# Sorted steps of two graph layers: fixed order with constant places plus 448 further steps, and the gathered rows summed between two pairs of steps

## The chip, the cores and the metric

The kernel runs on one core of a Trainium2 chip. The metric is device time in microseconds (us) for one execution of the whole program, as the median of several runs.

## The reference, cut to what matters

There are 6250 nodes with 64 features and 200,000 edges `(src, dst)`, sorted by `dst`. Four graph layers follow each other, each with a residual and a layer norm ahead of it. Layers 0 and 2 compute something for each edge (an attention score; a small network on both ends and the edge's attributes). Layers 1 and 3 only sum rows of a table over the edges:

```python
# layer 1: msg = xw[src] * norm[:, None];  out = segment_sum(msg, dst)
# layer 3: h = embeddings * out_deg**-0.5
#          agg = segment_sum(h[src], dst);  return agg * in_deg**-0.5
```

The factors of `src` are multiplied into the table first, so what is left is `sums[dst] += table[src]` for all edges. The change is about this sum. Layer 1 also counts how often each node is a source, which layer 3 needs.

## The kernel before, in words

Nodes lie in 49 tiles of 128. Edges lie in 1563 chunks of 128. In layers 1 and 3 (called n = 1 and n = 3 in the code) the table exists twice: as rows in HBM, and as `split[n]` in SBUF, where each of the 49 tiles holds its 64 features as three bf16 pieces, 192 columns. The sums of all nodes stay in seven banks of PSUM (`sums_at`), 64 columns a tile, over the whole layer.

An edge is summed in one of two ways.

**Gathered chunks.** For most chunks, GpSimd issues one indirect DMA a chunk (`edge_pool`, L449), which fetches the 128 source rows. A group is four chunks. For a group VectorE builds a one-hot of the destinations (`one_hot`, L496), ScalarE copies the next indices (`next_indices`, L462) once a ring place has landed, and TensorE does 12 matmuls of 64 columns (`add_rows`, L558), at places that it loads into four registers first. The ring holds four groups: GpSimd waits for `idx` of the place and for `agg`, the sum of the group that had it. There are 76 x 4 = 304 groups.

**Sorted steps.** The last 400 chunks are sorted during layer 0 by source tile, and within it by destination, into rows of 128 slots. Nothing is gathered for them. A step is one source tile against one block of 256 destinations. VectorE builds two one-hots for four steps at a time (`oh_ss`, L640, and `oh_sd`, L642). For a pair of steps TensorE does two matmuls of 256 columns into PSUM bank 7 (L609): each result counts, for each of 128 sources and 256 destinations, the edges between them. ScalarE copies the bank to SBUF as bf16 (`blk`, L485), and 12 matmuls of 64 columns (`add_blocks`, L573) multiply these counts with the source tile's three pieces and add them into `sums_at`. Bank 7 is one buffer: the next pair's matmuls wait for `took`, which the copy of this pair raises. `blk` has two halves, and the 12 matmuls of a pair are issued behind the next pair's two.

There are 1672 steps. Which tile and which block a step has depends on the data, so it is looked up: TensorE loads the places from a table (`step_places`), four or eight values at a time, and ScalarE loads the tiles (`take_tiles`) and copies each step's 192 columns out of `split[n]` into `tile_rows` (L483), two copies a pair, after a wait for `used`.

One loop turn holds eight groups, and each group is followed by one or two quads of steps, in the pattern `QUADS = (2, 1, 1, 2, 1, 1, 2, 1)`, 11 quads, 22 pairs in all. There are 38 turns, thus 836 pairs a layer. In layer 1 each group is followed by one or two counts of sources (`count_sources`, L583, four matmuls of 49 columns each, with two one-hots, L505 and L506), 12 a turn. TensorE's order in a turn is, for each group: load four places, 12 matmuls of the gathered rows; the counts; load the step places; then pair after pair.

The tables of the steps are worked out by VectorE, TensorE and ScalarE between the rounds of layer 0 (`map_rows`, `map_tiles`, `map_starts`, then `mark_steps` and `map_block` for four blocks of 418 steps), stored to HBM and loaded again ahead of layers 1 and 3.

Of the kernel before, what the change touches and what calls it, by code (L numbers as in the profile page):

```python
# [16 lines left out]
ALU = mybir.AluOpType  # L17
# [49 lines left out]
SSTEPS = WINDOWS * SLOTS + TILES * (SUPERS - 1)  # L67
PROUNDS = 76
PSTEPS = PROUNDS * U * R
TURN = 2  # L70
TURNS = PROUNDS // TURN
SG = 4
QUADS = (2, 1, 1, 2, 1, 1, 2, 1)
Q0 = [sum(QUADS[:n]) for n in range(len(QUADS) + 1)]
QPT = Q0[-1]
BPT = QPT * SG // 2
SPT = QPT * SG
SROW = SSTEPS + 6
XGROUPS = TURN * R // 2
XCOLS = TURNS * XGROUPS * U  # L80
SRC_SLOTS = 6
SRC_GROUPS = TURN * R + XGROUPS
SPARE_TILE = TILES + 1
SBLK, NSB = SSTEPS // 4, 4
# [12 lines left out]
assert SPT * TURNS == SSTEPS == SBLK * NSB and BPT % 2 == 0 and len(QUADS) == TURN * R and PROUNDS % TURN == 0  # L97
assert PSTEPS >= NP + TILES - 1 and XCOLS >= NS and SBLK <= 512 and SSTEPS < 2048 and 2 * 2 * P <= 512
# [7 lines left out]
def build_gnn(nc, x, src, dst, attr, wq, bq, wk, bk, wv, bv, wo, bo, wf, bf, gamma, beta,  # L106
              w_gcn, b_gcn, w1t, b1, w2, b2, wiht, whht, bih, bhh, out):
    with ExitStack() as ctx:
# [14 lines left out]
        lo_d, dl_d, offs_d = dram("lo_d", [P, SSTEPS], BF16), dram("dl_d", [P, SSTEPS], BF16), dram("offs_d", [2, SROW], I16)  # L123
# [71 lines left out]
        frow, fend, fnear, low_d, steps_in, mcol, back = (keep([NBLK]) for _ in range(7))  # L195
        frow_i, near_i = keep([NBLK], I32), keep([NBLK], I32)
        cnt16, tile_row = keep([NBLK], BF16), keep([NBLK])
        first_p, cap, scale_o, shift_o, rcol = keep([1]), keep([1]), keep([1]), keep([NSB]), keep([2])
        iota_s = keep([SBLK])
# [15 lines left out]
        dl_st, lo_st, offs_st = third_use([SSTEPS], BF16), third_use([SSTEPS], BF16), third_use([SROW], I16, 33)  # L215
        masks = [third_use([NBLK, SBLK], BF16, HALF) for _ in range(2)]
        loT, lowT, relT, farT = (third_use([NBLK, P], BF16, HALF) for _ in range(4))
        rowsT = third_use([2, NBLK * 33], BF16, HALF)
        iota_n, srow = third_use([SBLK]), third_use([SBLK], F32, 33)
# [6 lines left out]
        offs, prow = tables_use([2 * SROW], I16, 1), tables_use([PSTEPS], I16, 1)  # L226
# [45 lines left out]
        posf = keep([SBLK], F32, 33)  # L272
# [191 lines left out]
        def take_tiles(act, n, at, count):  # L464

            return nc.values_load_multi_w_load_instructions(
                offs[0:1, bass.ds(at + SROW, count)], engines=(mybir.EngineType.Activation,), min_val=0, max_val=(TILES - 1) * PIECES * D,
                skip_runtime_bounds_check_because="tiles are counted from none to all")[1]
# [93 lines left out]
        def step_places(at, count):  # L562

            return nc.values_load_multi_w_load_instructions(
                offs[0:1, bass.ds(at, count)], engines=(mybir.EngineType.PE,), min_val=0, max_val=(SUPERS - 1) * SUPER // P * D,
                skip_runtime_bounds_check_because="blocks are clamped where they are mapped")[1]

        def add_blocks(pe, n, b, to):
# [17 lines left out]

        def linear_pe(pe, n):

            s = L[n]
            pe.wait_ge(s_smap, 64 * (n // 2 + 1))  # L590
            with pe.Fori(0, TURNS) as i:
                order = 0
                for k, quads in enumerate(QUADS):
                    g = i * TURN * R + k
                    add_rows(pe, n, g, i * TURN + k // R, k % R)
                    if n == 1:
                        for _ in range(1 + k % 2):
                            count_sources(pe, n, i, order)
                            order += 1
                    to = step_places(i * SPT + Q0[k] * SG, quads * SG)  # L600
                    for j in range(quads):
                        c = Q0[k] + j
                        ss, sd = oh_ss[:, c % 2, :].rearrange("p (n u) -> p n u", u=SG), oh_sd[:, c % 2, :].rearrange("p (n u) -> p n u", u=SG)
                        pe.wait_ge(s["steps"], i * QPT + c + 1)
                        for m in range(SG // 2):
                            b = c * SG // 2 + m
                            pe.wait_ge(s["took"], i * BPT + b + 1)
                            for e in range(2):
                                mm = nc.tensor.matmul(ps[:, 7, e * SUPER:(e + 1) * SUPER], ss[:, :, 2 * m + e], sd[:, :, 2 * m + e],  # L609
                                                      start=True, stop=True)  # L610
                            mm.then_inc(s["made"], 1)
                            add_blocks(pe, n, b - 1, to[j * SG + 2 * m:j * SG + 2 * m + 2])
            to = step_places(SSTEPS, 2)
            pe.wait_ge(s["took"], TURNS * BPT + 1)
            add_blocks(pe, n, BPT - 1, to)

        def step_constants(dve, n):
# [5 lines left out]
            v.memset(tile_rows[:, :, :], 0.0).then_inc(s["used"], 1)  # L623
            v.memset(blk[:, :, :], 0.0).then_inc(s["took"], 1)
            dve.wait_ge(s["took"], 1)

        def linear_dve(dve, n):
# [3 lines left out]
            with dve.Fori(0, TURNS) as i:  # L631
                order = 0
                for k, quads in enumerate(QUADS):
                    g = i * TURN * R + k
                    dve.wait_ge(s["agg"], g + 1)
                    one_hot(dve, n, i * TURN + k // R, k % R)
                    for c in range(Q0[k], Q0[k + 1]):
                        at = bass.ds(i * SPT + c * SG, SG)
                        dve.wait_ge(s["made"], i * BPT + max(SG, c * SG // 2 + 2))
# [1202 lines left out]
```

## Time and profile before

| | us |
|---|---|
| median of 3 runs | 8712.33 (8709.35 to 8712.66) |
| profiled execution | 8719.15 |
| its span | 8717.4 |
| TensorE busy | 6711.1 |
| GpSimd busy | 5583.3 |
| VectorE busy | 3707.4 |
| ScalarE busy | 3084.5 |
| mean granted clock of TensorE, share of full speed | 0.538 |

The span runs from the first to the last recorded instruction; the rest of the profiled execution lies around it. The layers follow one another: 0 up to about 2400 us, 1 from about 2460 to 4486, 2 up to about 6600, and 3 from about 6750 to 8702. Busy time is a union of an engine's instructions, and register loads, branches and waits are not in it.

### The profile page before, as it was taken

To read this page: it belongs to the slowest core of one execution; us is meant where nothing else is said; L and a number is where in the kernel's file an instruction comes from. 1 tells how busy PE (TensorE), PEld (TensorE's weight loads), DVE (VectorE), ACT (ScalarE), POOL (GpSimd) and SP (SyncE) were. 2 spreads that over 40 slices of the span, in tenths; PEclk is the share of its full clock that TensorE was granted. 3 is DMA by queue.
4 is the path that set the end of the run, shared out by engine and by line. 5 is a ranking of instruction groups with operands and counts; after the bars stand their busy time and mean duration, and the time that the engine had idled before them with its cause. 6 is when DMAs were issued, how large, how long until landed. Compare 5 with 4: busy or idle time off the path is not lost.

```text
span 8717.4 us, 203994 instructions
## 1 busy us (share of the span) xinstructions
PE 6711.1 (77%) x51932; PEld 5824.6 (67%) x51937; DVE 3707.4 (43%) x10335; ACT 3084.5 (35%) x8720; POOL 5583.3 (64%) x5699
## 2 busy tenths in 40 slices
PE   6777888888666666666669999999996666666666
PEld 5777888887655555555559999999995444444444
DVE  5577666666643333333343333333333222222222
ACT  2111111111145455555532222222222555555554
POOL 3777777777445555555537777777771666666665
PEclk7555555555555555555555555555555555565555
DMA  2222222222111111111112222222221111111111
GB/s 67 63 62 61 60 60 59 60 59 60 48 36 29 30 30 29 30 30 30 29 25 40 40 39 39 40 39 40 39 39 23 33 31 31 31 30 31 31 30 33
DMA packets 458078, 351.91 MB, mean 40 GB/s; under 512 B 356002, under 2 KB 364453, under 8 KB 456393
## 3 DMA queue, kind: packets, MB, share of 16 engines
q0 software_dynamic: 182080, 280.47, 14.5%
q1 hardware_dynamic: 275945, 70.81, 3.9%
q8 instruction: 24, 0.39, 0.0%
q14 instruction: 29, 0.24, 0.0%
HBM read 338.68 MB, written 39.31 MB: 43 GB/s over the span
## 4 chain that ended last, share of the span: by engine, by line
PE 43%; issue 23%; DMA 13%; DVE 9%; POOL 6%; DVEq 2%; ACT 2%; ACTq 0%; POOLq 0%; SPq 0%
PE ps L609 12%; PE ps L573 11%; DMA gat<-rows,idx 8%; POOL gat L449 6%; PE ps L558 5%; PE ps L713 5%; DMA gat<-kv_rows,idx 5%; PE ps L685 3%; PE ps L1200 2%; PE ps L397 2%; DVE prod L1772 1%; DVE acc L526 1%; DVEq L526 1%; PE ps L583 1%; PE ps L701 1%
## 5 line engine op out<-in xcount | busy, mean ns | idle before, releaser
L449 POOL DMA_INDIRECT gat<-rows,idx x4048 | 3928.2, 970 | 2434.0 <-issue 1141.8
L449 POOL DMA_INDIRECT gat<-kv_rows,idx x1616 | 1626.7, 1007 | 572.0 <-issue 470.1
L609 PE MATMUL ps<-acc 128*128 128x256 bf16 x3344 | 1055.2, 407 | 827.0 <-issue 775.1
L713 PEld LDWEIGHTS ps<-qy,oht 128*128 128x128 f32 x6464 | 1522.0, 332 | 79.9 <-issue 3.9
L685 PE MATMUL ps<-msg,oh 128*128 128x69 f32 (+1 forms) x6480 | 1506.8, 412 | 4.8 <-DVE msg L1473 2.7
L640 DVE TENSOR_TENSOR acc<-acc 128x512 bf16<-128x512 bf16 x836 | 359.5, 430 | 2695.0 <-PE ps L609 2695.0
L713 PE MATMUL ps<-qy,oht 128*128 x6464 | 1483.4, 411 | 1.6 <-ACT oht L1045 0.9
L573 PEld LDWEIGHTS ps<-acc 128*128 128x128 bf16 x20088 | 1274.9, 127 | 304.0 <-issue 0.6
L685 PEld LDWEIGHTS ps<-msg,oh 128*128 128x128 f32 x6480 | 1473.6, 332 | 5.8 <-DVE msg L1473 2.9
L485 ACT CAST acc<-ps 128x512 bf16<-128x512 f32 x1672 | 979.0, 586 | 1211.6 <-PE ps L609 1208.8
L573 PE MATMUL ps<-acc 128*128 128x64 bf16 x20088 | 1331.7, 236 | 0.3
L609 PEld LDWEIGHTS ps<-acc 128*128 128x128 bf16 x3344 | 252.5, 125 | 1079.7 <-issue 862.4
L558 PE MATMUL ps<-gat,oh 128*128 128x64 bf16 x7296 | 474.8, 232 | 557.2 <-issue 489.1
L558 PEld LDWEIGHTS ps<-gat,oh 128*128 128x128 bf16 x7296 | 387.9, 126 | 648.3 <-issue 648.3
L526 DVE TENSOR_TENSOR acc<-acc,ps 128x69 f32 (+1 forms) x3248 | 693.0, 222 | 118.6 <-issue 19.9
L701 PE MATMUL ps<-identb,oh 128*128 128x128 bf16 x3240 | 503.9, 311 | 279.5 <-DVE oh L492 271.2
L1063 ACT COPY oht<-ps 128x512 f32<-128x512 f32 x404 | 236.4, 585 | 1208.5 <-PE ps L701 1208.5
L1772 DVE TENSOR_TENSOR prod<-ps,gat 128x256 f32<-128x256 f32 x404 | 171.6, 425 | 1147.7 <-DMA gat<-rows,idx 1089.1
L483 ACT COPY acc<-acc 128x192 bf16 x1672 | 506.0, 349 | 360.4 <-issue 285.6
L483 ACT COPY acc<-qy 128x192 bf16 x1672 | 505.7, 349 | 360.7 <-issue 286.3
L492 DVE TENSOR_TENSOR oh<-iota,dloc 128x512 f32<-128x512 f32 x810 | 558.1, 689 | 93.8 <-issue 65.1
L701 PEld LDWEIGHTS ps<-identb,oh 128*128 128x128 bf16 x3240 | 376.7, 154 | 331.2 <-DVE oh L492 313.5
(352 smaller groups left out, 5636.0 us busy)
## 6 DMA issues: line engine op xcount, KB each, us to landing
gat<-rows,idx POOLq DMA_INDIRECT x4048
att<-attr_s SPq DMA_DIRECT2D x1620, 16.0 KB
gat<-kv_rows,idx POOLq DMA_INDIRECT x1616
attr_s<-in_edge_attr SPq DMA_DIRECT2D x100, 250.0 KB
kv_rows<-stage SPq DMA_DIRECT2D x1, 1792.0 KB, 8.1
kv_rows<-stage SPq DMA_DIRECT2D x1, 1344.0 KB, 6.7
rows<-acc SPq DMA_DIRECT2D x1, 1344.0 KB, 6.3
rows<-qy SPq DMA_DIRECT2D x1, 1344.0 KB, 6.3
```

Source lines behind the costliest of these rows:

```text
L449: nc.gpsimd.indirect_dma_start(to[:, k, u, 0:width], None, table, bass.IndirectOffsetOnAxis(ap=idx[:, k, u:u + 1], axis=0)).then_inc(s["la ...
L483: nc.scalar.copy(tile_rows[:, b % 2, e * wide:(e + 1) * wide], rows_of[:, bass.ds(tiles[2 * m + e], wide)])
L485: nc.scalar.copy(blk[:, b % 2, :], ps[:, 7, :]).then_inc(s["took"], 1)
L492: ins = nc.vector.tensor_tensor(oh[:, kk, :, :], iota[:, :].unsqueeze(1).to_broadcast([P, U, P]), dloc[:, bass.ds(at, U)].unsqueeze(2).to_ ...
L526: ins = nc.vector.tensor_tensor(a, a, ps[:, 4 + bank, u * width:(u + 1) * width], ALU.add)
L558: mm = nc.tensor.matmul(to, ohp[:, k, :, u], gatp[:, k, u, m * D:(m + 1) * D], start=False, stop=False, skip_group_check=True)
L573: mm = nc.tensor.matmul(sums_at[:, bass.ds(to[e] + half * D, D)], blk[:, b % 2, e * SUPER + half * P:e * SUPER + (half + 1) * P], tile_row ...
L609: mm = nc.tensor.matmul(ps[:, 7, e * SUPER:(e + 1) * SUPER], ss[:, :, 2 * m + e], sd[:, :, 2 * m + e], start=True, stop=True)
L640: v.tensor_tensor(oh_ss[:, c % 2, :].rearrange("p (n u) -> p n u", u=SG), iota8[:, 0:P, :], lo_s[:, at].unsqueeze(1).to_broadcast([P, P, S ...
L685: mm = nc.tensor.matmul(ps[:, 4 + k % 2, u * width:(u + 1) * width], oh[:, k, u, :], rhs(u), start=True, stop=True)
L701: mm = nc.tensor.matmul(ps[:, b, u * P:(u + 1) * P], ohv[:, kk, u, :, 1], identb[:, :], start=True, stop=True)
L713: mm = nc.tensor.matmul(ps[:, 2 + b, u * D:(u + 1) * D], oht[:, b, u, :], qf[:, bass.ds(places[u] * D, D)], start=first is None, stop=True ...
```

## The change

**Order of the steps.** There are now 7 turns of 44 groups (308 groups in 77 rounds of four). A turn has seven source tiles of its own and 7 x 25 + 1 = 176 own steps: for each tile all 25 blocks of destinations, whether edges fall there or not, and one empty step. Tile and block of an own step are constants but for the turn number. TensorE therefore reads the tile's rows straight from `split[n]`, at an address that it works out from the loop's register, and adds into a constant place. What doesn't fit the fixed order (a row of slots that begins in a block where the tile already has a row) goes to 448 further steps, 64 a turn, with looked-up places, with `take_tiles` and the copies to `tile_rows` as before. In all 1680 steps, 840 pairs, 420 quads.

**Order on TensorE.** Each group has one own quad, and 16 of the 44 groups of a turn have a quad of further steps as well. The group's gathered rows are summed between the two pairs of its own quad, behind the 12 matmuls of the previous pair. The last pair's 12 matmuls are issued at the end of each turn. TensorE waits once more ahead of the loop, for the split rows (`s_stage`).

**Counting sources.** 60 counts for 44 groups (16 second ones, all in groups without further steps), 420 in the layer where there were 456.

**Tables.** Four blocks of 308 own steps and one of 448 further ones; only the last has places and tiles. One more segment of layer 0's loop. `map_starts` works out the fixed places.

```diff
-QUADS = (2, 1, 1, 2, 1, 1, 2, 1)
+TURNS = 7
+TURN_TILES = TILES // TURNS
+OWN = TURN_TILES * SUPERS + 1
+MORE = 64
+GROUPS = TURN * R
+MORE_AT = spread(MORE // SG, GROUPS)
...
 def take_blocks(act, n):
...
+            def take(i, b):
+                act.wait_ge(s["made"], i * BPT + (SG + b + 1))
+                nc.scalar.copy(blk[:, b % 2, :], ps[:, 7, :]).then_inc(s["took"], 1)
+
             with act.Fori(0, TURNS) as i:
-                for k, quads in enumerate(QUADS):
+                d = 0
+                for k in range(GROUPS):
                     next_indices(act, n, i * TURN + k // R, k % R)
-                    tiles = take_tiles(act, n, i * SPT + (Q0[k] * SG + 2), quads * SG)
-                    for m in range(quads * SG // 2):
-                        b = Q0[k] * SG // 2 + m
-                        act.wait_ge(s["used"], i * BPT + b + 1)
-                        for e in range(2):
-                            nc.scalar.copy(tile_rows[:, b % 2, e * wide:(e + 1) * wide], rows_of[:, bass.ds(tiles[2 * m + e], wide)])
-                        act.wait_ge(s["made"], i * BPT + (SG + b + 1))
-                        nc.scalar.copy(blk[:, b % 2, :], ps[:, 7, :]).then_inc(s["took"], 1)
+                    for m in range(SG // 2):
+                        take(i, Q0[k] * SG // 2 + m)
+                    if MORE_AT[k]:
+                        tiles = take_tiles(act, i * MORE + d * 2)
+                        for m in range(SG // 2):
+                            act.wait_ge(s["used"], i * (MORE // 2) + d + 1)
+                            for e in range(2):
+                                nc.scalar.copy(tile_rows[:, d % 2, e * wide:(e + 1) * wide], rows_of[:, bass.ds(tiles[2 * m + e], wide)])
+                            take(i, (Q0[k] + 1) * SG // 2 + m)
+                            d += 1
...
+        def block_product(n, at, rows_of, b, e):
+
+            for half in range(2):
+                to = sums_at[:, bass.ds(at + half * D, D)]
+                for m in range(PIECES):
+                    mm = nc.tensor.matmul(to, blk[:, b % 2, e * SUPER + half * P:e * SUPER + (half + 1) * P], rows_of(m), start=False, stop=False,
+                                          skip_group_check=True)
+            return mm
+
+        def add_own_blocks(n, b, i, c, m):
+
+            flat_rows = split[n].rearrange("p t c -> p (t c)")
             for e in range(2):
-                for half in range(2):
-                    for m in range(PIECES):
-                        mm = nc.tensor.matmul(sums_at[:, bass.ds(to[e] + half * D, D)],
-                                              blk[:, b % 2, e * SUPER + half * P:e * SUPER + (half + 1) * P],
-                                              tile_rows[:, b % 2, (e * PIECES + m) * D:(e * PIECES + m + 1) * D], start=False, stop=False,
-                                              skip_group_check=True)
+                step = min(c * SG + 2 * m + e, OWN - 2)
+                t, to = step // SUPERS, step % SUPERS
+                block_product(n, to * 2 * D, lambda p: flat_rows[:, bass.ds(i * (TURN_TILES * PIECES * D) + (t * PIECES + p) * D, D)], b, e)
+
+        def add_more_blocks(n, b, d, places):
+
+            for e in range(2):
+                mm = block_product(n, places[e], lambda p: tile_rows[:, d % 2, (e * PIECES + p) * D:(e * PIECES + p + 1) * D], b, e)
             mm.then_inc(L[n]["used"], 1)
...
+        def count_blocks(pe, n, i, c, before_last, between=None):
...
+            pe.wait_ge(s["steps"], i * QPT + c + 1)
+            for m in range(SG // 2):
+                pe.wait_ge(s["took"], i * BPT + (c * SG // 2 + m + 1))
+                for e in range(2):
+                    mm = nc.tensor.matmul(ps[:, 7, e * SUPER:(e + 1) * SUPER], ss[:, :, 2 * m + e], sd[:, :, 2 * m + e], start=True, stop=True)
+                mm.then_inc(s["made"], 1)
+                summing[m]()
+                if between is not None and m == 0:
+                    between()
...
             with pe.Fori(0, TURNS) as i:
-                order = 0
-                for k, quads in enumerate(QUADS):
-                    g = i * TURN * R + k
-                    add_rows(pe, n, g, i * TURN + k // R, k % R)
+                order, d, last = 0, 0, lambda: None
+                for k in range(GROUPS):
+                    g, b = i * GROUPS + k, Q0[k] * SG // 2
+
+                    def gathered():
+                        add_rows(pe, n, g, i * TURN + k // R, k % R)
+
+                    own = [(lambda b=b + m, k=k, m=m: add_own_blocks(n, b, i, k, m)) for m in range(SG // 2)]
+                    count_blocks(pe, n, i, Q0[k], [last, own[0]], gathered)
+                    last = own[1]
                     if n == 1:
-                        for _ in range(1 + k % 2):
+                        for _ in range(1 + EXTRA_AT[k]):
                             count_sources(pe, n, i, order)
                             order += 1
...
+                    if MORE_AT[k]:
+                        to, b = step_places(i * MORE + d * 2), b + SG // 2
+                        more = [(lambda b=b + m, d=d + m, to=to[2 * m:2 * m + 2]: add_more_blocks(n, b, d, to)) for m in range(SG // 2)]
+                        count_blocks(pe, n, i, Q0[k] + 1, [last, more[0]])
+                        last, d = more[1], d + SG // 2
+                pe.wait_ge(s["took"], i * BPT + (BPT + 1))
+                last()
```

VectorE's loop (`linear_dve`) keeps its order: the group's one-hot, the own quad's two one-hots, those of a further quad where there is one, the one-hots of the counts.

## Rows read from the trace of the kernel before

**Rows 1.** Page, parts 1 and 2: busy us (share) xinstructions; tenths in 40 slices.

```profile
PE 6711.1 (77%) x51932; PEld 5824.6 (67%) x51937; DVE 3707.4 (43%) x10335; ACT 3084.5 (35%) x8720; POOL 5583.3 (64%) x5699
...
PE   6777888888666666666669999999996666666666
...
PEclk7555555555555555555555555555555555565555
```

**Rows 2.** Stretches of layer 1 and layer 3: busy of each engine, clock, DMA.

```profile
2461.00:4486.00 2025.00, 1373.52 (x17165) 1043.63 (x17166) 759.18 (x2044) 1019.47 (x2811) 1186.87 (x1211) 0.57 0.14 30
6752.00:8702.00 1950.00, 1281.48 (x15365) 957.86 (x15367) 525.62 (x1134) 1019.65 (x2812) 1208.02 (x1212) 0.56 0.15 31
```

**Rows 3.** Chain that ended last, within layer 3: start us, us, what.

```profile
7509.70 1.86 issue
...
7521.76 1.21 issue
...
7536.55 0.83 PE ps L558 x12
7537.37 0.91 issue
7538.29 0.63 PE ps L609 x2
7538.92 0.64 PE ps L573 x12
...
7540.87 0.71 issue
```

**Rows 4.** Timeline of layer 3: start us, us, engine line op [idle before <-releaser].

```profile
7531.55 0.66 PE L558 MATMUL ps<-gat,oh 128*128 128x64 bf16 x12 [0.68 <-issue]
...
7536.53 0.61 ACT L483 COPY acc<-qy 128x192 bf16 x2 [0.59 <-issue]
...
7538.74 0.82 PE L573 MATMUL ps<-acc 128*128 128x64 bf16 x12
7538.95 0.58 ACT L485 CAST acc<-ps 128x512 bf16<-128x512 f32 x1 [1.82 <-PE ps L609]
...
7539.59 0.15 PEld L609 LDWEIGHTS ps<-acc 128*128 128x128 bf16 x2 [0.19 <-ACT acc L485]
```

**Rows 5.** Lines L573 and L558: register operations on TensorE's queue, min/median/max ns.

```profile
L573 PEldq FUSED_REGOPS  x6696: 37/44/56, 2464.1 to 8701.3; - x197
...
L558 PEldq FUSED_REGOPS  x2432: 37/37/42, 2461.2 to 8696.9; - x188
```

**Rows 6.** Line L483: ScalarE's copies in layers 1 and 3, first to last start.

```profile
L483 ACT COPY acc<-acc x1672: 345/351/357, 2463.5 to 4485.8; 128x192 bf16 x186
L483 ACT COPY acc<-qy x1672: 345/351/357, 6755.4 to 8700.0; 128x192 bf16 x186
```

**Rows 7.** Groups by line, 3000 to 4000 (first) and 7000 to 8000: gathers.

```profile
L449 POOL DMA_INDIRECT gat<-rows,idx x601 | 588.4, 979 | 412.2 <-PE ps L558 209.9 <-issue 201.9 <-ACT idx L462 0.3
...
L449 POOL DMA_INDIRECT gat<-rows,idx x623 | 622.0, 998 | 378.6 <-PE ps L558 193.7 <-issue 184.3 <-ACT idx L462 0.6
```

**Rows 8.** Timeline of layer 3: two gathers and VectorE beside the second.

```profile
7512.99 0.94 POOL L449 DMA_INDIRECT gat<-rows,idx  x1 [0.30 <-issue]
...
7513.99 0.69 DVE L642 TENSOR_TENSOR acc<-acc 128x1024 bf16<-128x1024 bf16 x1
...
7514.24 1.25 POOL L449 DMA_INDIRECT gat<-rows,idx  x1 [0.30 <-issue]
```

**Rows 9.** Chain that ended last, within layer 1, at the counts of sources.

```profile
3503.97 0.17 PE ps L583 x4
...
3509.11 0.38 PE ps L583 x8
```

**Rows 10.** Groups by line, VectorE, 1900 to 2300 (maps of layer 0).

```profile
L1651 DVE SCALAR_TENSOR_TENSOR stage<-h,stage 124x418 bf16<-124x418 f32 x16 | 9.4, 649 | 0.1
...
L1644 DVE TENSOR_SCALAR h<-h 124x4 f32<-124x4 f32 x4 | 0.7, 170 | 0.1
```

More of the change, by code:

```diff
@@ L66 @@
 SUPERS = (TILES + 1) // 2
-SSTEPS = WINDOWS * SLOTS + TILES * (SUPERS - 1)
-PROUNDS = 76
+TURNS = 7
+TURN_TILES = TILES // TURNS
+OWN = TURN_TILES * SUPERS + 1
+MORE = 64
+NOWN, NMORE = TURNS * OWN, TURNS * MORE
+SSTEPS = NOWN + NMORE
+PROUNDS = 77
 PSTEPS = PROUNDS * U * R
-TURN = 2
-TURNS = PROUNDS // TURN
+TURN = PROUNDS // TURNS
+GROUPS = TURN * R
 SG = 4
-QUADS = (2, 1, 1, 2, 1, 1, 2, 1)
-Q0 = [sum(QUADS[:n]) for n in range(len(QUADS) + 1)]
-QPT = Q0[-1]
+spread = lambda n, of: [(j + 1) * n // of > j * n // of for j in range(of)]
+MORE_AT = spread(MORE // SG, GROUPS)
+XGROUPS = 16
+LESS = spread(XGROUPS, GROUPS - MORE // SG)
+EXTRA_AT = [not MORE_AT[k] and LESS[k - sum(MORE_AT[:k])] for k in range(GROUPS)]
+QPT = GROUPS + MORE // SG
+Q0 = [k + sum(MORE_AT[:k]) for k in range(GROUPS + 1)]
 BPT = QPT * SG // 2
-SPT = QPT * SG
-SROW = SSTEPS + 6
-XGROUPS = TURN * R // 2
 XCOLS = TURNS * XGROUPS * U
 SRC_SLOTS = 6
-SRC_GROUPS = TURN * R + XGROUPS
+SRC_GROUPS = GROUPS + XGROUPS
 SPARE_TILE = TILES + 1
-SBLK, NSB = SSTEPS // 4, 4
+SBLK, NSB = NOWN // 4, 5
+BLOCKS = [(m * SBLK, SBLK) for m in range(NSB - 1)] + [(NOWN, NMORE)]
 TPR = 3
@@ L214, in build_gnn @@
         third_use = region(stage_all)
[L215 to L219, printed above, removed]
+        dl_st, lo_st, offs_st = third_use([SSTEPS], BF16), third_use([SSTEPS], BF16), third_use([NMORE], I16, 33)
+        masks = [third_use([NBLK, NMORE], BF16, HALF) for _ in range(2)]
+        third_use([NMORE])
+        loT, lowT, relT, farT, relmT = (third_use([NBLK, P], BF16, HALF) for _ in range(5))
+        rowsT = third_use([NBLK * 33], BF16, HALF)
+        iota_n = third_use([SBLK])
         scratch = region(stage_all)
@@ L596, in linear_pe @@
                     if n == 1:
-                        for _ in range(1 + k % 2):
+                        for _ in range(1 + EXTRA_AT[k]):
                             count_sources(pe, n, i, order)
                             order += 1
[L600 to L612, printed above, removed]
@@ L1209, in map_steps @@
             def map_steps(m):
-                mask = masks[m % 2]
+                mask, width, own = masks[m % 2], BLOCKS[m][1], m < NSB - 1
                 pe.wait_ge(s_given, m + 3)
@@ L1621, in map_starts @@
-            def map_starts():
+                v.tensor_reduce(on(tile_row), spare_f[:, :, 0:TILES], AX.X, ALU.add)
+                v.memset(on(first_of), 0.0)
+                link(v.memset(fell[:, :], 0.0))
+                link(v.tensor_reduce(first_of[0:HALF, 0:NBLK // 2], spare_f[:, 0:NBLK // 2, P // 2:P // 2 + TILES], AX.X, ALU.max))
+                link(v.tensor_tensor(on(more), on(mcol), on(first_of), ALU.is_gt))
+                v.tensor_copy(on(cnt16), on(more)).then_inc(s_given, 1)
@@ new lines, in map_starts @@
+                link(v.tensor_tensor(on(more_end), on(more_end), totals, ALU.subtract))
+                link(v.tensor_tensor(on(more_at), on(more_end), sums, ALU.add))
+                link(v.tensor_tensor(on(more_end), on(more_at), on(more), ALU.add))
+            def mark_steps(m):
+                own, width = m < NSB - 1, BLOCKS[m][1]
+                begin, end = (frow, fend) if own else (more_at, more_end)
+                v.tensor_scalar(on(mcol), on(begin), -float(m * SBLK if own else 0), None, ALU.add)
+                link(v.tensor_scalar(on(back), on(end), -float(m * SBLK if own else 0), None, ALU.add))
+                mask, seen = masks[m % 2], iota_s[0:HALF, 0:width]
@@ new lines, in map_block @@
+                cols = slice(first, first + width)
+                dve.wait_ge(s_summed, m + 3)
+                if m < NSB - 1:
+                    v.scalar_tensor_tensor(dl_st[:, cols], ps[:, 7, 0:SBLK], -float(SUPER * first), iota_n, ALU.add, ALU.add).then_inc(s_mapped, 1)
+                else:
+                    v.tensor_scalar(dl_st[:, cols], ps[:, 7, 0:width], -float(SUPER), None, ALU.add)
+                    dve.wait_ge(s_summed, m + 4)
+                    v.tensor_scalar(offs_st, ps[0:33, 6, 0:width], cap[0:33, :], scale_o[0:33, :], ALU.min, ALU.mult).then_inc(s_mapped, 1)
```

168 lines of the change are left out of this document (84 added, 84 removed).

## The prediction, made before the changed kernel ran

> **What bounds the kernel now.** I read the page first, then the two stretches that the edit touches, then the chain of waits and the timeline inside one loop turn. TensorE is the busiest engine [rows 1], but its share falls in the middle and at the end of the slices: these are layers 1 and 3, where it is busy for 66 to 68% and GpSimd for 59 to 62% [rows 2]. The copies of L483 mark the two loops: 2022 us in layer 1, 1945 us in layer 3 [rows 6]. Nothing outside them is edited but the maps in layer 0, so the question is what paces a turn.
>
> The chain in layer 3 names TensorE and nothing else: its matmuls, and "issue" between them [rows 3]. A group with one quad takes 5.03 us: 0.83 + 0.91 from the gathered matmuls to the first pair, 1.31 from pair to pair (7538.29 to 7539.60), 1.98 from the second pair to the next gathered matmuls (7539.60 to 7541.58). The 0.91 and the 0.71 are loads of four values into registers; with two quads eight values are loaded and the gap is 1.86, so a value costs 0.24 us. The 1.31 is no matmul time: the two wide matmuls end after 0.63, ScalarE's copy takes 0.58, and the next weights are loaded 0.06 us after it (7538.95 + 0.58 to 7539.59) [rows 4]. It is the round trip through bank 7, with some 0.2 us of TensorE idle in it.
>
> Test of these pieces: one quad 5.03, two quads 0.83 + 1.86 + 3 x 1.31 + 1.98 = 8.60, and 0.50 at the turn's end (a gap of 1.21 where 0.71 stands otherwise). 5 x 5.03 + 3 x 8.60 + 0.50 = 51.45, by 38 turns 1955 us, against 1945 [rows 6]. The pieces hold to 0.5%.
>
> GpSimd is the second server. A gather takes 0.94 and 0.30 to issue [rows 8]. Over a thousand microseconds, busy time and "issue" idle by gather are (622.0 + 184.3) / 623 = 1.294 us in layer 3 and (588.4 + 201.9) / 601 = 1.315 in layer 1; the rest of its idle time waits for TensorE [rows 7]. Four gathers are 5.18 and 5.26 us a group.
>
> **The change on TensorE, layer 3.** Call the own quad's pairs A and B, the further quad's C and D.
>
> A to gathered: two wide matmuls, the previous pair's 12, four values loaded. That is today's stretch from a pair to the gathered matmuls, 1.98. Its end is set by the queue's own work, not by the array: in a stretch of faster matmuls (0.66 for 12 instead of 0.83) the gap ahead was 0.68 and stayed [rows 4]. So register operations count here. Today's 12 matmuls of a pair have 6696 / 1674 = 4 of them, at 44 ns: one for each of four places, though three matmuls name each place anew [rows 5]. An own pair reads 12 operands at addresses made from the loop's register, but three pieces of one tile make three different ones, six where two tiles meet. If equal addresses go on sharing, 3 to 6 operations replace 4: I take 1.98 as it is. Bounds: 1.94 with three, 1.98 + 8 x 0.044 = 2.33 with one for every matmul.
>
> Gathered to B: 12 matmuls at 0.053, 0.64, as the part of L573 in the chain [rows 3]. A's copy (0.58) runs under these and under the loads: its wait is gone.
>
> B to the next A: the round trip, 1.31. Even 12 operations (0.53) more would fit beside the 1.09 of matmuls, as the queue works ahead of the array.
>
> Group: 1.98 + 0.64 + 1.31 = 3.93. A further quad adds B to C 1.98 (12 matmuls and four loads again), C to D 1.31, D to A 1.31, in place of B to A 1.31: 3.29. ScalarE's part there (four values, then two copies, 0.61) starts when B is copied, 1.25 after B. Loading four values leaves it idle for 0.59 [rows 4], with up to 0.2 behind its index copy: through at 2.45 to 2.65. C's bank is ready at 1.98 + 0.63 = 2.61, so this costs nothing, by little. At the turn's end the round trip and the branch are open: about 1.2. Turn: 44 x 3.93 + 16 x 3.29 + 1.2 = 226.8; by 7: 1587 us. The 4 groups and 4 pairs more are in this.
>
> **Layer 1.** Four matmuls of a count (0.17) fit in the 0.2 free behind B; eight (0.38) overrun it by 0.16 [rows 9]; ahead of C a count costs its 0.17. 16 x (0.16 + 0.17) x 7 = 37: 1624 us. The 36 counts saved were on the path and are part of this.
>
> **GpSimd.** 308 x 4 = 1232 gathers: 1594 us in layer 3 (1.294), 1620 in layer 1 (1.315). The lower bound is 1232 x 1.245 = 1534, no gather disturbed. So the two servers stand within 0.5% of each other in both layers, and what TensorE would gain beyond this is not to be had. A ring of four groups evens out a group of 7.2 and one of 3.9 us, not for nothing: I add 1% to the slower: 1640 and 1610.
>
> **What moves off the path.** ScalarE loses 2 x (1672 - 448) copies of 0.349, 854 us busy; it idled 1.82 ahead of its casts [rows 4], so this gives nothing itself. VectorE has 420 pairs of one-hots for 418, and fewer for counts; its 526 and 759 us a layer [rows 2] lie in 1600. It builds a quad's when the quad two before is multiplied, a whole group ahead; uncovered, its 1.5 us a group would be added, 460 us a layer. The wait for `s_stage` ahead of the loop ends before the first rows are stored, let alone gathered: 0. ScalarE's wait for landed rows (`next_indices`) stands ahead of A's copy, and with it B: if rows land late, B waits 0.20 + 0.58 behind them instead of 0.64, inside GpSimd's pace.
>
> **Layer 0.** The masks are 4 x 308 + 448 = 1680 columns for 1672. `map_starts` and `map_tiles` get some 20 small operations (0.17) and lose as many large as they get: about 3 us on VectorE, one more segment 0.5 [rows 10]. Bounds 0 and 8; I take +4, on the path.
>
> **Sum.** 2022 - 1640 = 382, 1945 - 1610 = 335. 8719 - 382 - 335 + 4 = 8006 in the profiled execution, whose own time is 7 above the median: 7999 us, 8.2% less.
>
> **Rivals.**
>
> *TensorE at full clock, GpSimd alone as bound.* TensorE is granted 0.56 to 0.57 here [rows 2]. With fewer gaps it may get more. A to gathered stays 1.98; gathered to B is 0.47; a wide pair is 0.2 shorter, so the round trip is 1.1. Group 3.55, further quad 3.08, turn 206.7, a layer 1447: GpSimd binds alone. At its present pace (1630 and 1604 with a start) the time is 7983, hardly another; at 1545, with its gathers undisturbed, 8719 - 477 - 400 + 4 - 7 = 7839. Against it: where TensorE was 9 tenths busy and more the granted clock was 0.5 [rows 1]. The Trainium skill ("TensorE: Matmul & The Clock Gate", Part 1) says that the throttled clock is the default and sustained activity releases it; by it these two layers would come to the full-clock case above. The slices of layers 0 and 2 do not agree with it.
>
> *VectorE holds up GpSimd.* A gather that began while VectorE compared took 1.25 instead of 0.94 [rows 8]; the mean of 0.998 says that now one in five or six pays this. GpSimd will run without a rest, and its four gathers and VectorE's runs will come at a fixed distance. If two of four paid 0.31, a group would take 4 x 1.245 + 0.62 = 5.60, a layer 1725: 8719 - 297 - 220 + 4 - 7 = 8199. The Trainium skill ("SBUF — State Buffer", Who interferes with whom) has it harsher: where the two engines want the port pair that they share, the one that starts first keeps it for its whole instruction. The extra 0.31 is less than the 0.69 of the comparison beside it.
>
> *No sharing of addresses.* With 12 operations for each own pair, 28 of a turn's 44 groups have 2.33 ahead of their gathered matmuls (16 follow a further pair): turn 236.6, layers 1656 and 1693, with 1% 1673 and 1710: 8719 - 312 - 272 + 4 - 7 = 8132. For it: the addresses change from one matmul to the next, where today's repeat three times in a row.
>
> *Each address takes several operations; slower.* With n for every one of the 12, the 28 stretches grow by 0.53n - 0.18, and the 12 behind B by 0.53n - 1.0 (an estimate: 1.31 less the 0.47 in which 12 matmuls were issued at best [rows 4], plus their four operations). All is lost when a turn is (2022 + 1945) / 14 - 226.8 - 2.6 (the half of layer 1's counts) = 54 us longer. At n = 2 it is 28 x 0.88 = 25; at n = 3 it is 28 x 1.41 + 44 x 0.59 = 65. So from just under three operations an address, 36 a pair, the kernel is slower: at three 8719 - 717 + 14 x 65 + 4 - 7 = 8909. Against it: today's places take one operation each [rows 5].
>
> *The change does nothing:* if the loads of constant places stayed, or the chain's wait was another than bank 7. The arithmetic of the turn leaves no room for it.
>
> **How the numbers follow.** Forecast (7940 to 8090) 0.58; GpSimd alone and less disturbed (below that) 0.12; VectorE holding GpSimd, or the two servers meeting badly (to 8250) 0.14; no sharing of addresses 0.10; two operations an address or more, still a gain, 0.01; no difference 0.02; slower 0.03. The range of 8 in 10 is 7900 to 8190, into both neighbours. 0.2%, 17 us, is about what a measurement tells from no change. Faster 0.95, same 0.02, slower 0.03.
>
> **What the profile after would show.** Copies to `tile_rows` 448 a layer. The wide matmuls of A and B 2.6 us apart, B and the next A 1.3. Register operations of an own pair 3 to 6 (12: no sharing; 36: the slower rival). GpSimd over 95% busy with issue in both layers, hardly waiting for L558. Mean of a gather: about 1.00; at 1.1 VectorE holds it. Granted clock: near 0.57; well above it, the first rival. The loops 1640 and 1610 long. I would be wrong if TensorE waited long for `land`, for `steps` or for C's `took`.

## The result, and the profile after

The changed kernel takes 7983.55 us (median of four runs, 7979.37 to 7988.61), the kernel before on the same chip 8710.84. The ratio is 0.9165, 95% interval 0.9149 to 0.9181: 8.35% less time. The forecast was 7999, its range 7900 to 8190. The profiled execution has a span of 7986.7 us for 8717.4, 731 less.

The page of the profile after, parts 1 to 4 (beside [rows 1]):

```profile
PE 6424.9 (80%) x51960; PEld 5632.7 (71%) x51961; DVE 3701.8 (46%) x10295; ACT 2328.5 (29%) x6289; POOL 5671.1 (71%) x5731
...
POOL 3777777777745777777747777777777177777776
PEclk7555555555556777777765555555555566666676
...
q8 instruction: 334, 5.47, 0.3%
...
PE 26%; DMA 21%; issue 17%; POOL 13%; DVE 11%; ACT 4%; ACTq 3%; DVEq 3%; POOLq 0%; SPq 0%
```

The chain by engine on the page before:

```profile
PE 43%; issue 23%; DMA 13%; DVE 9%; POOL 6%; DVEq 2%; ACT 2%; ACTq 0%; POOLq 0%; SPq 0%
```

The chain of waits that named only TensorE in these layers now goes through gathers and their landings as well (DMA 21% for 13%, POOL 13% for 6% over the span). GpSimd's slices are even through layers 1 and 3. The two stretches show it at 76% busy without its issue time, and TensorE at a granted clock of 0.75 and 0.68 of full speed, where it was 0.57 and 0.56 [rows 2]:

```profile
2461.00:4086.00 1625.00, 1196.20 (x17098) 930.38 (x17098) 748.50 (x1977) 639.59 (x1594) 1238.55 (x1223) 0.75 0.19 39
6350.00:7971.00 1621.00, 1175.54 (x15458) 889.32 (x15459) 533.86 (x1141) 641.90 (x1596) 1237.92 (x1229) 0.68 0.19 39
```

The gathers by line (out of layer 1, 3000 to 3800, then of layer 3, 7000 to 7700), and the first and last of each layer from the timeline:

```profile
L459 POOL DMA_INDIRECT gat<-rows,idx x608 | 615.4, 1012 | 185.3 <-issue 171.9 <-PE ps L576 11.6 <-ACT idx L472 1.8
...
L459 POOL DMA_INDIRECT gat<-rows,idx x532 | 538.1, 1011 | 162.1 <-issue 150.8 <-PE ps L576 8.8 <-ACT idx L472 2.4
```

```profile
2449.87 0.94 POOL L459 DMA_INDIRECT gat<-rows,idx  x1 [141.09 <-DMA rows<-acc]
...
4071.15 0.94 POOL L459 DMA_INDIRECT gat<-rows,idx  x1 [0.30 <-issue]
...
6346.08 0.94 POOL L459 DMA_INDIRECT gat<-rows,idx  x1 [171.18 <-DMA rows<-qy]
...
7961.19 0.94 POOL L459 DMA_INDIRECT gat<-rows,idx  x1 [0.30 <-issue]
```

Before, 210 and 194 us of every thousand were GpSimd's waits for TensorE [rows 7]. Now what is put down to PE and ACT is part of the ordinary 0.30: in each layer every one of the 1231 gaps is 0.3 us. From the first start to the last end, GpSimd takes 1622 us in layer 1 and 1616 in layer 3, where it took 2006 and 1929. That is 383 + 313 = 696 of the 731 us. Another 37 are the ends of the layers: from the last gather to the first of layer 2 it is 78 us for 99, from the last gather to the end of the span 25 for 41, as less work is queued on TensorE behind GpSimd. Layer 2 took 7 more, layer 0 ended 5 earlier; the first gather of layer 1 lies between 2445.9 and 2455.9 us in the nine profiles with the changed kernel's layer 0, so neither is the change.

TensorE now waits for rows that are not there yet. The chain of waits in layer 3 (start us, us, what):

```profile
7307.56 0.82 PE ps L576 x12
7308.39 0.43 PE ps L625 x2
7308.82 0.64 PE ps L591 x12
...
7309.50 0.62 PE ps L625 x2
7310.12 0.64 PE ps L591 x12
7310.76 0.27 issue
7311.03 0.93 PE ps L576 x12
...
7313.02 2.82 DMA gat<-rows,idx
```

From one group's gathered matmuls to the next it is 3.47 us here, less than the 3.93 of the forecast. GpSimd needs 4 x 1.312 = 5.25 us a group (1616 us for 1232 gathers), so TensorE gets ahead of it and then waits for a landing, as the timeline has it for the next group:

```profile
7315.96 0.63 PE L576 MATMUL ps<-gat,oh 128*128 128x64 bf16 x12 [1.93 <-DMA gat<-rows,idx]
```

### The profile page after: what moved, and what is told of

Same layout as the page of the kernel before. It is cut to its first block, busy times and chain, and to the rows that moved or that the text cites. A ratio compares the mean times of both kernels' runs of the same rounds, so it can differ in the third digit from the quotient of the medians.

```text
span 7986.7 us, 192389 instructions
## 1 busy us (share of the span) xinstructions
PE 6424.9 (80%) x51960; PEld 5632.7 (71%) x51961; DVE 3701.8 (46%) x10295; ACT 2328.5 (29%) x6289; POOL 5671.1 (71%) x5731
## 3 DMA queue, kind: packets, MB, share of 16 engines
q8 instruction: 334, 5.47, 0.3%
q14 instruction: 213, 1.74, 0.1%
## 4 chain that ended last, share of the span: by engine, by line
PE 26%; DMA 21%; issue 17%; POOL 13%; DVE 11%; ACT 4%; ACTq 3%; DVEq 3%; POOLq 0%; SPq 0%
DMA gat<-rows,idx 16%; POOL gat L459 13%; PE ps L625 5%; PE ps L761 5%; DMA gat<-kv_rows,idx 5%; PE ps L576 5%; PE ps L733 3%; PE ps L1249 3%; ACT acc L488 3%; ACTq L476 2%; PE ps L591 2%; PE ps L407 2%; DVE acc L544 1%; DVE prod L1837 1%; DVEq L544 1%
## 5 line engine op out<-in xcount | busy, mean ns | idle before, releaser
L459 POOL DMA_INDIRECT gat<-rows,idx x4080 | 4020.2, 985 | 1633.1 <-issue 1072.5
L625 PE MATMUL ps<-acc 128*128 128x256 bf16 x3360 | 1048.6, 403 | 286.2 <-ACT acc L488 173.7
L591 PEld LDWEIGHTS ps<-acc 128*128 128x128 bf16 x12768 | 702.1, 116 | 199.3 <-issue 6.0
L591 PE MATMUL ps<-acc 128*128 (+1 forms) x12768 | 725.8, 218 | 4.3 <-ACT acc L488 3.8
L675 DVE TENSOR_TENSOR acc<-acc 128x1024 bf16<-128x1024 bf16 x840 | 575.5, 685 | 0.4
L625 PEld LDWEIGHTS ps<-acc 128*128 128x128 bf16 x3360 | 255.3, 123 | 437.9 <-ACT acc L488 315.1
L472 ACT COPY idx<-sidx 128x4 int32 (+1 forms) x1424 | 269.1, 189 | 899.8 <-DMA gat<-rows,idx 859.5
```

Source lines behind the costliest of these rows:

```text
L459: nc.gpsimd.indirect_dma_start(to[:, k, u, 0:width], None, table, bass.IndirectOffsetOnAxis(ap=idx[:, k, u:u + 1], axis=0)).then_inc(s["la ...
L591: mm = nc.tensor.matmul(to, blk[:, b % 2, e * SUPER + half * P:e * SUPER + (half + 1) * P], rows_of(m), start=False, stop=False, skip_grou ...
L675: v.tensor_tensor(oh_sd[:, c % 2, :].rearrange("p (n u) -> p n u", u=SG), iota8[:, :, :], dl_s[:, bass.ds(at, SG)].unsqueeze(1).to_broadca ...
```

## The experiments

Each ran beside the kernel before on the same chip. "Before" has medians of 8710.84 to 8716.96 in the four sets.

**Three of four chunks gathered, in the changed kernel.**

```diff
-                    for u in range(U):
+                    for u in range(U if n in (0, 2) else U - 1):
                         nc.gpsimd.indirect_dma_start(
...
-            pe.wait_ge(L[n]["land"][k], (r + 1) * 16 * U)
+            pe.wait_ge(L[n]["land"][k], (r + 1) * 16 * (U - 1))
...
-                    mm = nc.tensor.matmul(to, ohp[:, k, :, u], gatp[:, k, u, m * D:(m + 1) * D], ...
+                    mm = nc.tensor.matmul(to, ohp[:, k, :, u], gatp[:, k, min(u, U - 2), m * D:(m + 1) * D], ...
```

> The changed kernel, but in layers 1 and 3 only three of a group's four chunks are gathered (the fourth's matmuls are done with the third's rows, so the sums are others). 924 gathers a layer for 1232. If GpSimd is what binds after the change (1616 to 1622 us a layer in its profile, no gather later than 0.30 us after the last), the layers fall to what TensorE needs: between the 1447 us worked out for the full clock and the 1587 (1624 in layer 1) for the low one; with a granted clock of about 0.7 some 1520 and 1555, the kernel about 7820 us, and GpSimd waits for TensorE again. If the two servers bind together as in the forecast, it gains 30 us at most (7950). If TensorE or VectorE paces alone, nothing: 7984.

7673.5 us, ratio 0.8802 (0.8787 to 0.8817): 310 us less than the changed kernel. GpSimd was the bound, and the two were not close. The gathers span 1449 and 1464 us. The stretches of layers 1 and 3, and the gathers by line (6400 to 7400):

```profile
2461.00:3904.00 1443.00, 1102.22 (x16910) 853.51 (x16911) 740.50 (x1957) 624.92 (x1574) 948.14 (x920) 0.85 0.17 34
6190.00:7641.00 1451.00, 1076.41 (x15179) 806.39 (x15178) 526.17 (x1127) 622.17 (x1568) 944.97 (x914) 0.79 0.16 33
```

```profile
L459 POOL DMA_INDIRECT gat<-rows,idx x627 | 650.6, 1038 | 350.1 <-issue 246.3 <-PE ps L576 98.2 <-ACT idx L472 5.6
```

GpSimd waits for TensorE again, and TensorE's clock is 0.85 and 0.79 of full speed. The layers are shorter than the 1587 and 1624 of the forecast, and shorter than the 1520 and 1555 expected of this run. The timeline of TensorE shows why:

```profile
7098.10 0.62 PE L625 MATMUL ps<-acc 128*128 128x256 bf16 x2
7098.55 0.82 PE L591 MATMUL ps<-qy,acc 128*128 x12
7099.62 0.83 PE L576 MATMUL ps<-gat,oh 128*128 128x64 bf16 x12 [0.25 <-issue]
...
7101.56 0.63 PE L625 MATMUL ps<-acc 128*128 128x256 bf16 x2 [0.33 <-ACT acc L488]
7102.01 0.53 PE L591 MATMUL ps<-qy,acc 128*128 x12
7103.09 0.79 PE L576 MATMUL ps<-gat,oh 128*128 128x64 bf16 x12 [0.55 <-issue]
7103.71 0.62 PE L625 MATMUL ps<-acc 128*128 128x256 bf16 x2
...
7105.11 0.62 PE L625 MATMUL ps<-acc 128*128 128x256 bf16 x2 [0.43 <-ACT acc L488]
...
7106.67 0.62 PE L625 MATMUL ps<-acc 128*128 128x256 bf16 x2 [0.59 <-ACT acc L488]
...
7107.98 0.62 PE L625 MATMUL ps<-acc 128*128 128x256 bf16 x2 [0.32 <-ACT acc L488]
...
7110.00 0.63 PE L576 MATMUL ps<-gat,oh 128*128 128x64 bf16 x12 [1.05 <-issue]
```

A to gathered is 1.52 (7098.10 to 7099.62) and 1.53 (7101.56 to 7103.09) where the 12 matmuls in it are those of an own pair, and 2.02 (7107.98 to 7110.00) where they are those of a further pair. Over layer 3 the two cases have medians of 1.54 (203 times) and 1.97 (105 times). The clock does not make this difference: the 12 matmuls of 0.82 ran at its lower level and those of 0.53 at its higher one, and both heaps lie at the same place at either level. B to C is 1.40 here (7103.71 to 7105.11) and C to D 1.56.

**Three of four chunks gathered, in the kernel before.** The same three edits on its lines.

> The kernel before with the same omission: 912 gathers a layer for 1216, TensorE's work as it was. The prediction says that TensorE alone paces its turns (51.45 us from its pieces): no change, 8712 within 0.3%. If the meeting of GpSimd and TensorE cost something before, it is over 1% faster, 8620 or less.

8716.07 us, ratio 1.0001 (0.9992 to 1.0011). A quarter of GpSimd's work taken away changed nothing. Before the change TensorE's chain alone set the pace, as the sum of its pieces had said.

**Gathered rows ahead of the first pair, in the changed kernel.**

```diff
-                    count_blocks(pe, n, i, Q0[k], [last, own[0]], gathered)
+                    gathered()
+                    count_blocks(pe, n, i, Q0[k], [last, own[0]])
```

> The changed kernel, but a group's gathered rows are summed ahead of its own quad's first pair, as before, not between its pairs. Theory: the stretch with the four loads (1.98 us) covers the round trip of bank 7 wherever it stands, so a group costs TensorE the same 3.93 us (A to B 1.31, B to gathered 1.98, gathered to A 0.64), and GpSimd binds anyway: 7984 within 0.3%. Rival: the place between the pairs is what hides the copy of bank 7, and without it every group is 0.6 us longer on TensorE (5.8 us a group for GpSimd's 5.2): two layers of some 1790, 8320 us.

7965.73 us, ratio 0.9136 (0.9121 to 0.9151). The constant places alone bring all of the gain; the move of the gathered rows adds nothing to them. GpSimd waits for nobody here either: 1622 and 1601 us. No run separates the places that TensorE no longer loads from the copies that ScalarE no longer makes; of the two it is TensorE's loads that stand on the chain before [rows 3].

**Only the move, in the kernel before.** `add_rows` and the counts go behind the first pair of a group's first quad.

```diff
-                    add_rows(pe, n, g, i * TURN + k // R, k % R)
...
                             add_blocks(pe, n, b - 1, to[j * SG + 2 * m:j * SG + 2 * m + 2])
+                            if j == 0 and m == 0:
+                                add_rows(pe, n, g, i * TURN + k // R, k % R)
```

> The kernel before, with only the order changed: the gathered rows (and the counts of sources) are summed behind the first pair of the group's first quad; steps stay looked up. Theory: a group's loads of places (four or eight values) now stand behind its last pair and cover that pair's round trip, and the loads ahead of the gathered matmuls cover the first pair's: 1.98 + 1.98 + 0.64 = 4.60 for a group with one quad where it was 5.03, 0.43 us less in each of 304 groups, 131 us a layer, the kernel about 8450. Rival: the order gives nothing alone, 8712; or most of the whole gain (729 us), 8100 or less.

8316.1 us, ratio 0.9537 (0.9521 to 0.9553): 401 us, not 260. So each part helps alone, the move by 401 us and the constants by 751, and both together by 727 (each against the runs of before on its own chip). They take away the same idle time, and the constants alone already end at GpSimd. The chain of this kernel in layer 3:

```profile
7502.67 0.82 PE ps L558 x12
7503.49 0.44 PE ps L604 x2
7503.93 0.64 PE ps L573 x12
...
7505.92 0.63 PE ps L604 x2
7506.55 0.64 PE ps L573 x12
7507.19 0.58 issue
7507.77 0.63 PE ps L604 x2
7508.40 0.64 PE ps L573 x12
7509.04 0.71 issue
7509.75 0.82 PE ps L558 x12
```

Two stretches with loads stand in a group, 1.85 (7505.92 to 7507.77) and 1.98, and the round trip of 1.31 is gone under each. The first was expected at 1.98 too. In a group with one quad it stands directly behind gathered matmuls and is shorter still: in layer 3 a median of 1.72 with four values and 2.64 with eight, where I had 1.98 and 2.93. Some 0.25 us less on average, in eight groups of 38 turns and two layers, is about 150 us, for the 141 that the expectation missed.

**Hardly any comparison of steps on VectorE, in the changed kernel.**

```diff
-            v.tensor_tensor(oh_ss[:, c % 2, :].rearrange("p (n u) -> p n u", u=SG), iota8[:, 0:P, :], ...
+            v.tensor_tensor(oh_ss[:, c % 2, 0:4 * SG].rearrange("p (n u) -> p n u", u=SG), iota8[:, 0:4, :], ...
-            v.tensor_tensor(oh_sd[:, c % 2, :].rearrange("p (n u) -> p n u", u=SG), iota8[:, :, :], ...
+            v.tensor_tensor(oh_sd[:, c % 2, 0:4 * SG].rearrange("p (n u) -> p n u", u=SG), iota8[:, 0:4, :], ...
```

> The changed kernel, but the two comparisons for a quad's steps cover 4 of their 128 and 256 columns only (the rest of the one-hots stays zero, so the sorted steps' sums are left out); same count of instructions and waits. Theory: a gather's mean of 1.011 and 1.006 us for an undisturbed 0.944 is VectorE's comparisons, and GpSimd is the bound: with most of them gone 1232 x 1.245 = 1534 us for 1622 and 1616, the kernel near 7815 (TensorE has shown 1449 to 1464 in the run with three gathers). Rival: the longer gathers come from GpSimd's own running without rest, and the time stays at 7984.

7840.62 us, ratio 0.9003 (0.8988 to 0.9018): 143 less than the changed kernel. The gathers by line, 6800 to 7500:

```profile
L459 POOL DMA_INDIRECT gat<-rows,idx x557 | 530.7, 953 | 169.7 <-issue 156.0 <-PE ps L576 7.9 <-ACT idx L472 5.8
```

A gather takes 0.953 here for 1.011. The layers are 1562 and 1548 us, by 60 and 68 shorter. VectorE's comparisons of the steps cost the changed kernel these 128 us through GpSimd, though the chain passes through them for less than 0.1 us at a time in layer 1 and only here and there in layer 3; the rest to 143 lies within the ends and the other layers.

**Three of four chunks, and the gathered rows first.** Both edits from above.

> Three of four chunks gathered, as in the run at 7673 us (sums are others), and the gathered rows ahead of the own quad's first pair. GpSimd no longer covers TensorE here. If the place of the gathered rows is worth nothing to TensorE once the steps' places are constants (3.93 us either way), 7673 within 25. If their place between the pairs is worth the wait for bank 7's copy, 0.6 us in 616 groups, it is about 8000.

7765.58 us, ratio 0.892 (0.8905 to 0.8935), 92 more than with the rows between the pairs. So the place is worth something to TensorE, and GpSimd hides it. It lies in layer 1 for the most part: 1524 us for 1449, in layer 3 1485 for 1464. In layer 1 a count's 0.17 us [rows 9] fits in the free time behind B only where a wait for the copy follows; with the gathered rows first, loads follow. B to the next gathered matmuls then takes 1.88 on average in layer 1, with the counts in it, and 1.61 in layer 3 without: 54 us over the 196 places. The counts ahead of C cost nothing in either order. What the 21 us of layer 3 are was not taken apart.

**Comparing with one value a partition.** The gathered rows first; each quad's one-hots by eight comparisons of a row with a value.

```diff
+            ss, sd = (a[:, c % 2, :].rearrange("p (n u) -> p n u", u=SG) for a in (oh_ss, oh_sd))
+            for u in range(SG):
+                v.tensor_scalar(ss[:, :, u], iota256[:, 0:P], lo_f[:, bass.ds(at + u, 1)], None, ALU.is_equal)
+                ins = v.tensor_scalar(sd[:, :, u], iota256[:, :], dl_f[:, bass.ds(at + u, 1)], None, ALU.is_equal)
+            ins.then_inc(s["steps"], 1)
```

> A try at a faster version: the changed kernel with the gathered rows first (7966 us), and each quad's one-hots built by eight comparisons of a row of numbers with one value a partition (128 and 256 columns, written with a step of four, the values as f32), where there were two comparisons of two tensors. VectorE gets longer, some 2.3 us a quad for 1.0, 3.0 us a group in layer 3 and 4.5 in layer 1, under GpSimd's 5.2. If only the comparison of two tensors in SBUF holds up GpSimd, a gather's mean falls from 1.00 to about 0.95 and the kernel to some 7830. If any comparison does, the mean stays or rises with VectorE's time and the kernel is at 7966 or above. If VectorE gets on the path in layer 1, above 8000.

9038.33 us, ratio 1.0383 (1.0366 to 1.04), slower than the kernel before. The timeline of layer 3:

```profile
7899.97 2.61 POOL L460 DMA_INDIRECT gat<-rows,idx  x1 [0.30 <-issue]
7900.34 0.37 DVE L677 TENSOR_SCALAR acc<-acc 128x128 bf16<-128x128 bf16 x1 [4.29 <-PE ps L626]
7900.54 0.50 DVE L678 TENSOR_SCALAR acc<-acc 128x256 bf16<-128x256 bf16 x1
...
7901.95 0.51 DVE L678 TENSOR_SCALAR acc<-acc 128x256 bf16<-128x256 bf16 x1
...
7902.88 2.68 POOL L460 DMA_INDIRECT gat<-rows,idx  x1 [0.30 <-issue]
```

A gather that meets this run is held until the last of the eight is over (7902.46): 2.61 us for 0.94. By the starts in the profile the gather began first, 0.37 us ahead of the first comparison, and was held all the same. The means of a gather are 1.44 and 1.43, the layers 2154 and 2134 us. The rival with VectorE holding GpSimd is real; the comparisons of two tensors are the mild form of it. The Trainium skill ("SBUF — State Buffer", Who interferes with whom) names `tensor_scalar` among the operations that can take the shared port pair for their whole length, and says of `tensor_tensor` that it contends only with GpSimd's reads. The first agrees with this run, as far as the hold goes. The second can agree with the others, where a gather beside such comparisons is up to 0.5 us longer: the gather also reads its indices (`idx`) from SBUF. No run separates that read from the rest of a gather.

**The changed kernel, and two orders, in five rounds on one chip.**

> The changed kernel once more, on the same chip as the next two and in more rounds, so that they can be compared: 7984 within 0.2%.

> The changed kernel with the gathered rows ahead of the first pair, again (7966 before). If the 18 us were real they come again: 7960 to 7972. They stand in layer 3 alone, where a gather took 0.993 us on average for 1.006; if that was chance, 7984.

In the third the gathered rows come first where `n == 3`, and between the pairs where `n == 1`.

> Gathered rows first in layer 3 only, between the pairs in layer 1, where their place there was worth 75 us to TensorE once GpSimd was relieved. As GpSimd binds in both layers, layer 1 takes 1622 us either way and the time is that of the run before, 7966; if TensorE counted in layer 1 it would be lower than both.

| | us | ratio to before |
|---|---|---|
| changed | 7981.35 | 0.9154 (0.9142 to 0.9167) |
| gathered rows first | 7968.36 | 0.9144 (0.9131 to 0.9156) |
| first in layer 3 only | 7974.40 | 0.9147 (0.9135 to 0.9160) |

The 18 us came again as 13, with ratio intervals that overlap by over half of their width: gathered rows first is at best 0.2% faster, and this is not settled. In the profiles the difference stands in layer 3, as expected: its gathers span 1599 us with the rows first and 1604 with them first there alone, for 1613, and their mean is 0.994 and 0.997 for 1.005. Why a gather is shorter in that order was not looked into. It is the fastest version that computes everything.

## Why the prediction was right, and which steps missed

**The bound before** was right: TensorE's chain, and nothing of GpSimd's (the run with three of four chunks before the change, ratio 1.0001).

**GpSimd as the second server** was the step that made the number. 1620 and 1594 us were worked out; 1622 and 1616 came. Both rest on a wrong reading of [rows 7]: I added the idle time put down to "issue". In layer 3 that is too little, as gaps put down to PE and ACT hold the ordinary 0.30 as well. 0.998 + 0.30 = 1.298 a gather, times 1232, is 1599, and the mean rose to 1.007. In layer 1 it is too much, 0.336 a gather for 0.30, or 44 us; the mean of a gather rose from 0.979 to 1.012, or 41 us. That 1620 was met to 2 us is luck.

**TensorE's sum** is the step that failed. "1587 us" and "1624 us" were to set the end together with GpSimd, with 1% for their meeting. Relieved of GpSimd the gathers of the two layers span 1464 and 1449, and in the changed kernel TensorE never held GpSimd up. The forecast had named a long wait for `land` as a sign of being wrong, and it came: TensorE waited some 200 us a layer for landings.

What was off is the stretch with an own pair's 12 matmuls and four loads in it. The forecast gave it 1.98, as behind today's pairs, with "3 to 6" register operations for an own pair. The trace after has nearly none:

```profile
L591 PEldq FUSED_REGOPS  x2086: 37/51/56, 2456.9 to 7969.4; - x190
```

448 further pairs at 4 are 1792 of these; the 1232 own pairs have 294, which is 21 in each of 14 turns, as many as seven tiles have pieces: 0.24 a pair. The stretch is 1.54 by the median where it ends at gathered matmuls and 1.41 where it ends at C. About four operations fewer at 44 ns are 0.18 us; what the rest of the 0.44 and 0.57 is, no run shows. The rival without sharing, and the slower one, had nothing to stand on.

The size of it, with the means of layer 3 in the run with three of four chunks: 203 x (1.98 - 1.63) = 71 us behind own pairs, 112 x (1.98 - 1.41) = 64 from B to C, and 308 x (0.64 - 0.605) = 11 from gathered to B. Against these, C to D takes 1.57 for 1.31, 30 us. "This costs nothing, by little" did not hold: B to C became so short that C's bank is full before ScalarE is through with its loads and copies (at 7105.73 in the timeline above; ScalarE copies it from 7106.04). The six turn's ends are 20 us longer. 1587 - 71 - 64 - 11 + 30 + 20 = 1491; TensorE's stretches there add up to 1485.

**The clock** was a second miss, with little effect. The argument against a rise was "where TensorE was 9 tenths busy and more the granted clock was 0.5". It rose to 0.68 to 0.75, and to 0.79 to 0.85 with GpSimd relieved. The busy layers 0 and 2 do f32 matmuls, these do bf16; whether that is the reason no run shows. The Trainium skill's rule ("TensorE: Matmul & The Clock Gate", Part 1) that sustained activity lifts the throttle agrees with layers 1 and 3, and still not with 0 and 2. What the clock gives back here is 0.16 us from gathered to B (0.64 at the lower level, 0.48 at the higher), some 20 us a layer, of which 11 are left in the mean above. The 1.98 behind a further pair is the same at both levels, and so is the pair-to-pair 1.30.

**The 1% for two servers meeting** was unfounded, as there was one server. The forecast's sum took 717 us off. Measured by the gathers the two loops lost 696, and 37 more came off the two ends, where TensorE has less queued behind GpSimd: 733. The forecast had no term for the ends, but held 32 us of them unsaid, as it set the copies' 2022 and 1945 against gathers, which before took 2006 and 1929. The number is good to 16 us because GpSimd's bound cut the error of TensorE's sum off, and the rest partly cancels.

**Rivals.** The first, TensorE near its full clock and GpSimd alone as the bound, had the bound right, and with GpSimd at its present pace it gave 7983, the measured time; I treated it as hardly another time. Its reason was wrong. It made a wide pair 0.2 shorter and the round trip 1.1, and in the timeline above the 12 matmuls start 0.45 behind the wide pair at both levels, and the round trip stays 1.30. Its 1447 lies near the 1464 by luck. VectorE holding up GpSimd is a true mechanism, worth 60 and 68 us in the two layers, but most of it in layer 3 and about half in layer 1 was in the durations of before already (means of 0.997 and 0.980, for 0.94 undisturbed), and the 0.31 in two of four gathers did not come (the mean is 1.01, not 1.10).

**The move between the pairs.** The sum gave a group 3.93 us with the rows in either place, without saying so. The runs bear out that the place hardly matters in layer 3 (21 us in 1464); in layer 1 it covers the counts, which the forecast did not see.

**Turn's end.** I had 1.2 us beside the round trip, and the wait is longer. The timeline of TensorE at a turn's end in layer 3:

```profile
7509.87 0.62 PE L625 MATMUL ps<-acc 128*128 128x256 bf16 x2 [3.81 <-issue]
```

It is 3.5 to 4.0 us at each of the twelve ends inside the layers; GpSimd works on through them.

**Layer 0.** "+4" was not seen; the first gather of layer 1 came 5 earlier, within what profiles differ by.

## What to carry to other kernels

When a chain is shortened, work out the pace of the next server as carefully as that of the chain: here GpSimd's 1232 gathers gave the time to 1%, and everything that TensorE gained beyond was hidden. Two edits that hide the same wait don't add up, so try each alone: the constants gave 751 us, the order 401, both 727. An engine off the chain can still cost time through a port: look at the mean of one instruction of the bounding engine, not only at its waits.

## What the runs showed of the hardware

The granted clock of TensorE depends on more than its busy share. In the run with three of four chunks it is 0.50 in layer 0 at 87% busy and in layer 2 at 98%, and 0.85 in layer 1 at 76% (1102 of 1443 us):

```profile
1000.00:2000.00 1000.00, 870.42 (x4324) 836.25 (x4322) 606.34 (x2003) 172.53 (x542) 730.42 (x721) 0.50 0.23 59
4000.00:6000.00 2000.00, 1959.11 (x9215) 1850.45 (x9214) 745.45 (x2404) 502.08 (x1604) 1511.89 (x1602) 0.50 0.24 40
```

Not every matmul gains by the higher clock. In that run the matmuls of 64 columns of L591 start 53 ns apart at the lower level and 29 ns apart at the higher (medians); those of 256 columns (L625) start 216 ns apart at both. What sets them apart was not tested; their moving operand is read with a step of four elements.

A loop body that got longer (44 groups for 8) is fetched more: the page counts 334 and 213 packets of instructions, 5.47 and 1.74 MB, for 24 and 29 packets and 0.63 MB before, and the gap at the turn's end rose from 1.21 [rows 3] to 3.81. The Trainium skill ("Runtime: NRT & Kernel Launch", Instruction fetch mechanics) says that a taken branch to a target outside what the engine holds waits for its fetch; the packets and the gap agree with it, though no run changed the length of the body alone.

Comparisons by `tensor_scalar` in bf16 that write with a step of four held a gather until their run was over: eight in a row made it 2.61 us long, where the `tensor_tensor` comparisons of the changed kernel add 0.52 at most (1.46 for 0.94).
